# A new table of places for all steps of a four-batch kernel, and waits that every head-group load makes itself

## The chip, the core and the metric

The kernel runs on one core of a Trainium2 chip. Each engine of the core runs its own list of instructions in order: TensorE (PE, with its weight loads as PEld), VectorE (DVE), ScalarE (ACT), GpSimd (POOL) and SyncE (SP), which here only issues DMAs; ScalarE and GpSimd issue DMAs too. Engines meet by semaphores. The metric is the device time of one execution in microseconds (us).

## What is computed

Two layers, each of a cross-attention and a feed-forward part, over x of 4 batches x 256 rows x 128 columns and a context of 4 x 512 x 96. The reference, cut:

```
x = x + tanh(g_xattn[0]) * L0_xattn(layernorm(x), ctx)   # one head of 128, softmax over 512 keys
x = x + tanh(g_ffn[0])   * L0_ffn(layernorm(x))          # gate/up/down of 352, inputs and weights rounded to FP4 by blocks of 16
x = x + tanh(g_xattn[1]) * L1_xattn(layernorm(x), ctx)   # 16 heads of 8, softmax over 512 keys, then a two-layer MLP
x = x + tanh(g_ffn[1])   * L1_ffn(layernorm(x))          # 8 experts of 512, each row goes to the one with the highest router probability
```

## The kernel before

Each batch goes through three chains. **A** is the first cross-attention: ctxT, k0, aT, q0 and, for both row tiles t, the score step s0 or s1 (matmul, row maximum on VectorE, exponent on ScalarE), pT (transposes), pv (values; VectorE then writes x1). A also makes the keys and values of the second cross-attention: v0, k1, v1. **B** is the first feed-forward part (xq, gate, up, hq, hqT, down, where the xq and hq steps round to FP4 on VectorE and GpSimd) and the queries of the second cross-attention (c_stat, c_ln, cT, q1). **C** is the second cross-attention in four head groups g of four heads: eight score steps s{g}_{i} for the row maxima (TensorE into the two halves of psB, the maximum on VectorE), n_split and nT (the maxima, split in three and transposed), eight exponent steps e{g}_{i} (TensorE into the two halves of psA, the exponent on ScalarE) and values{g}; then the MLP (oT, outT, w1, w2) and the routing (d_stat, d_ln, dT, logit ... rank, dest). A name with a batch behind a dot, such as s0_0.1, is that step of that batch. After the last rank a plan is made and 15 tiles of rows pass through their experts.

For C the keys and queries are split into three bfloat16 parts. k1_rest and k1_last (GpSimd) with k1_mid (ScalarE) make the parts of k; q1_rest, q1_mid and q1_last those of q. SP stores them to DRAM (k1_store, q1_store, three DMAs each, line 458) and loads them back stacked, for each group one DMA into ks and one into qs (load0 to load3, line 466). n_move{g} (line 580) puts the split maxima under the stack of qs, for which the e steps wait. At the start of 13 steps ScalarE's queue also writes 650 KB of blank rows to DRAM, which the routing needs later.

What every engine does in which order comes from one table, PLACES. Each step has four numbers in it, one for each batch; all steps of all batches are sorted by them, and every engine walks this one list and runs its share of each step, with that share's waits. So a number moves a step on all the engines that have a share in it. An engine that waits for a share holds up all that stands behind it. SP's share of ctxT loads the context of the next batch.

On VectorE, a_ln of batch 0 is used for the zeroing of qs and ks and the constant bqs (lines 1629 to 1632), and w_scale to w_out quantize the weights of the feed-forward part.

The stretch from a load of group 0 to the loads of the others relies on the order: load0 waits for the stored parts, and the other loads, which stand behind it on SP, don't wait for them again.

Of the kernel before, what the change touches and what calls it, by code (L numbers as in the profile page):

```python
# [58 lines left out]
        (1, 32, 87, 148, "ctxT"), (3, 38, 92, 158, "k0"), (2, 36, 85, 175, "a_stat"), (4, 41, 93, 184, "a_ln"),  # L59
        (5, 48, 95, 190, "aT"), (0, 26, 28, 29, "w_scale"), (6, 51, 101, 203, "q0"), (7, 27, 177, 612, "w_norm"),  # L60
        (9, 54, 110, 224, "s0"), (8, 30, 62, 544, "w_magic"), (10, 39, 98, 165, "v0"), (11, 56, 112, 233, "pT0"),
        (12, 33, 136, 466, "w_add"), (17, 60, 122, 240, "pv0"), (13, 217, 298, 346, "w_sub"),
# [5 lines left out]
        (34, 84, 154, 285, "b_stat"), (37, 90, 149, 288, "b_ln"), (40, 99, 200, 294, "xq_amax"),  # L68
        (42, 102, 205, 305, "xq_inv"), (43, 103, 213, 314, "xq_exp"), (44, 104, 215, 318, "xq_magic"),
        (45, 105, 216, 320, "xq_add"), (49, 107, 219, 330, "xq_sub"), (50, 100, 228, 351, "xqT"),  # L70
# [7 lines left out]
        (89, 183, 319, 447, "c_stat"), (94, 189, 329, 451, "c_ln"), (96, 197, 335, 457, "cT"),  # L78
# [33 lines left out]
        (358, 496, 592, 656, "w2"), (361, 505, 593, 657, "d_stat"), (369, 509, 614, 653, "d_ln"),  # L112
        (377, 521, 619, 658, "dT"), (386, 526, 623, 659, "logit"), (391, 527, 625, 660, "equal"),
        (394, 528, 626, 661, "prefer"), (419, 529, 635, 662, "first"), (426, 530, 641, 663, "choose"),
        (431, 535, 642, 664, "route"), (440, 538, 644, 665, "gate"), (450, 557, 646, 666, "rank"),
        (476, 573, 627, 667, "dest"),],
}
# [78 lines left out]
def flamingo_kernel(nc, a):  # L196
    out = a["out"]
    with ExitStack() as ctx:
# [129 lines left out]
        b12 = room(F)[0:E]  # L328
# [1627 lines left out]
```

## Time and profile before

| | us |
|---|---|
| median of 3 runs (310.35 to 311.12) | 310.56 |
| profiled execution, first to last instruction (span) | 307.5 |
| median of the runs less the span | 3.06 |
| TensorE busy (share of the span) | 248.8 (81%) |
| VectorE busy | 198.2 (64%) |
| ScalarE busy | 160.5 (52%) |
| GpSimd busy | 97.1 (32%) |
| TensorE waiting for loads of qs, 6 waits | 12.1 |

Of the profiled execution only the span is given, and times in the trace count from its start. Busy times are means over stages with different limits: the weights and first batches until some 77 us, the four batches of C side by side until some 258 us, the experts after that. TensorE's clock has two levels, 1.2 and 2.4 GHz; the granted clock of a stretch is the mean as a share of the upper. TensorE's busy time holds 68 matmuls of no use (keep_busy) in the last batch and before the experts.

### The profile page before, as it was taken

How to read it: one execution, taken by the hardware profiler on the slowest of the kernel's cores; microseconds unless marked ns; L12 is line 12 of the kernel's file. 1: busy time of each engine (PE TensorE's matmuls, PEld its weight loads, DVE VectorE, ACT ScalarE, POOL GpSimd, SP SyncE). 2: the span in 40 equal slices, each digit the busy share in tenths (PEclk: the TensorE clock that was granted, in tenths of full speed). 3: DMA queues.
4: the chain of work that ended last, by engine and by line, in shares of the span. 5: the costliest groups of instructions: out<-in, count | busy, mean ns of one | idle time of the engine just before them, and what ended most of it. 6: DMA issues, size and time to landing. Idle time of an engine off the chain costs nothing.

```text
span 307.5 us, 7297 instructions
## 1 busy us (share of the span) xinstructions
PE 248.8 (81%) x2672; PEld 138.6 (45%) x2676; DVE 198.2 (64%) x521; ACT 160.5 (52%) x375; POOL 97.1 (32%) x224
## 2 busy tenths in 40 slices
PE   3169676668278896798999999999899987989983
PEld 1025422433125343154545555554544443469983
DVE  4695348853369996577989999579865113625532
ACT  2215473365123866275686778687658722136641
POOL 4101322471115451124335425422421031205544
PEclk9999799977869999599999999999999999899998
DMA  4528212249952067225103120520210100296740
GB/s 109 152 62 237 80 51 87 90 133 306 256 75 90 18 211 229 84 46 125 41 4 91 46 62 15 191 56 24 77 41 8 64 35 2 77 285 192 203 116 11
DMA packets 30112, 31.39 MB, mean 102 GB/s; under 512 B 5428, under 2 KB 25067, under 8 KB 30077
## 3 DMA queue, kind: packets, MB, share of 16 engines
q1 hardware_dynamic: 19693, 19.43, 23.5%
q10 hardware_dynamic: 9520, 9.90, 9.9%
q0 software_dynamic: 864, 1.59, 1.5%
q8 instruction: 22, 0.36, 0.5%
q14 instruction: 13, 0.11, 0.1%
HBM read 15.80 MB, written 15.42 MB: 102 GB/s over the span
## 4 chain that ended last, share of the span: by engine, by line
PE 37%; DVE 22%; DMA 12%; POOL 7%; issue 7%; ACT 7%; SPq 6%; POOLq 0%; DVEq 0%
DMA qs<-q_parts 8%; DVE nmx L1501 7%; PE psB L602 6%; PE psC L602 6%; PE psA L602 5%; PE psG L602 5%; PE psD L607 3%; PE psX L607 3%; PE psG L607 2%; DMA k_parts<-k1p 2%; POOL rstd L1725 2%; ACT pT L1178 2%; SPq L499 2%; SPq L458 1%; DMA pT<-row_dram 1%
## 5 line engine op out<-in xcount | busy, mean ns | idle before, releaser
L1501 DVE TENSOR_REDUCE nmx<-psB 128x1 f32<-128x512 f32 x128 | 82.6, 678 | 23.9 <-PE psB L602 23.3
L1178 ACT ACTIVATE pT<-psA 128x512 f32<-128x512 f32 x128 | 70.8, 598 | 14.6 <-PE psA L602 13.5
L602 PE MATMUL psB<-ks,qs 112*128 112x512 bf16 x128 | 46.8, 396 | 14.4 <-DMA qs<-q_parts 12.1
L602 PE MATMUL psA<-qs,ks 115*128 115x256 bf16 x256 | 44.7, 276 | 2.8 <-DMA qs<-nmT 1.6
L602 PEld LDWEIGHTS psA<-qs,ks 115*128 115x128 bf16 x256 | 21.0, 98 | 22.8 <-ACT pT L1178 8.3
L602 PE MATMUL psC<-pT,v_live 128*32 128x256 f32 x512 | 30.9, 382 | 0.3 <-ACT ou L1186 0.3
L602 PEld LDWEIGHTS psB<-ks,qs 112*128 112x128 bf16 x128 | 11.3, 97 | 36.2 <-DMA qs<-q_parts 14.7
L1931 POOL DMA_INDIRECT out_rows<-pT x15 | 14.7, 983 | 25.2 <-DVE pT L1614 23.7
L602 PEld LDWEIGHTS psC<-pT,v_live 128*32 128x32 f32 x512 | 15.5, 110 | 12.5 <-issue 3.6
L602 PE MATMUL psG<-k1p,onesb 128*128 128x512 bf16 x68 | 18.8, 406 | 0.3 <-issue 0.2
L1220 ACT ACTIVATE pT<-psA,b_tiles 128x128 f32<-128x128 f32 x32 | 9.1, 368 | 17.2 <-PE psA L602 17.2
L1112 ACT ACTIVATE p<-psD,nmx 128x512 f32<-128x512 f32 x8 | 5.5, 687 | 18.4 <-DVE nmx L1358 18.4
L1186 ACT COPY ou<-psC 128x256 f32<-128x256 f32 x16 | 5.9, 369 | 16.5 <-PE psC L602 16.5
L607 PE MATMUL psG<-guT,xqT 128*32 128x352 f32 x128 | 13.7, 503 | 0.5 <-DVE u L1379 0.5
L1876 POOL DMA_INDIRECT row_dram<-pay,desti x8 | 8.2, 1029 | 18.6 <-issue 13.1
L607 PE MATMUL psD<-k0T,q0T 128*32 128x512 f32 x64 | 11.1, 773 | 3.4 <-ACT q0T L1104 2.1
L1745 POOL TENSOR_TENSOR q_norm<-hid,q_inv 128x352 f32<-128x352 f32 x8 | 6.3, 786 | 21.7 <-DVE q_inv L1312 21.7
L1718 POOL TENSOR_TENSOR ve<-mv,eps_t 128x2 f32<-128x2 f32 x16 | 3.3, 207 | 30.2 <-DVE mv L1286 30.2
L1751 POOL TENSOR_TENSOR hid<-q_add,q_scale 128x352 f32<-128x352 f32 x8 | 6.3, 786 | 19.7 <-DVE q_add L1330 19.7
L1735 POOL CAST nmp<-nmx 128x8 bf16<-128x8 f32 x16 | 3.1, 195 | 28.9 <-DVE nmx L1501 28.9
L1725 POOL TENSOR_TENSOR rstd<-ve,neg_half 128x2 f32<-128x2 f32 x16 | 11.5, 717 | 0.0
L1768 POOL TENSOR_TENSOR k1r<-k1T,k1p 128x512 f32<-128x512 f32 x4 | 4.6, 1154 | 20.5 <-ACT k1p L1076 20.5
(225 smaller groups left out, 474.7 us busy)
## 6 DMA issues: line engine op xcount, KB each, us to landing
row_dram<-blank ACTq DMA_DIRECT2D x13, 650.0 KB, 5.0
ks<-k_parts SPq DMA_DIRECT2D x16, 192.0 KB, 3.2
w1s<-in_L_ffn_W SPq DMA_DIRECT2D x11, 256.0 KB, 3.0
pT<-row_dram SPq DMA_DIRECT2D x15, 130.0 KB, 2.8
k_parts<-k1p SPq DMA_DIRECT2D x4, 384.0 KB, 2.6
qs<-q_parts SPq DMA_DIRECT2D x16, 96.0 KB, 3.4
k_parts<-k1p SPq DMA_DIRECT2D x4, 256.0 KB, 3.1
w1s<-in_L_ffn_W ACTq DMA_DIRECT2D x4, 256.0 KB, 3.1
```

What stands on the lines that cost most here:

```text
L499: sp.dma_start(dst, src).then_inc(loaded, 16)
L602: return nc.tensor.matmul(o, l, r, start=start, stop=stop, **k)
L607: last = nc.tensor.matmul(o[32 * j:32 * j + 32, :], l[:, 32 * j:32 * j + 32], r, start=start, stop=stop, skip_group_check=True)
L1178: nc.scalar.activation(pT[:, o:o + 512], psA[:, (i % 2) * 512:(i % 2) * 512 + 512], ACT.Exp).then_inc(*probs.step(b, f"e{g}_{i}"))
L1186: nc.scalar.copy(ou[:, g * LQ:(g + 1) * LQ], psC[:, 0:LQ]).then_inc(*ou_ready.step(b, f"g{g}"))
L1220: nc.scalar.activation(slot(ehT, k, F, H_RING)[:, c * P:(c + 1) * P], up_bank(k, c), ACT.Gelu, bias=b1_tiles[:, k * FC + c:k * FC + c + 1] ...
L1501: nc.vector.tensor_reduce(nmx[:, col:col + 1], psB[:, (i % 2) * 512:(i % 2) * 512 + 512], AX_X, ALU.max, negate=True).then_inc(*maxima.ste ...
L1725: nc.gpsimd.tensor_tensor(rstd[:, o:o + NT], ve[:, o:o + NT], neg_half[:, :], ALU.pow).then_inc(*steps.step(b, f"{p}_rs"))
L1745: nc.gpsimd.tensor_tensor(q_norm[:, o:o + n].rearrange("p (n i) -> p n i", i=QB), src.rearrange("p (n i) -> p n i", i=QB), wide(q_inv[:, o ...
L1751: nc.gpsimd.tensor_tensor(dst.rearrange("p (n i) -> p n i", i=QB), q_add[:, o:o + n].rearrange("p (n i) -> p n i", i=QB), wide(q_scale[:, ...
L1876: nc.gpsimd.indirect_dma_start(row_dram[:, :], bass.IndirectOffsetOnAxis(desti[:, t:t + 1].bitcast(U32), 0), pay[:, t * PAY:(t + 1) * PAY] ...
L1931: nc.gpsimd.indirect_dma_start(out, bass.IndirectOffsetOnAxis(token, 0), slot(eo, k, D), None, bounds_check=T - 1, oob_is_err=False).then_ ...
```

## The change

All numbers of PLACES are new; the steps and their instructions stay the same. Of the table the diff shows the lines of a few steps that are named later. Two waits change with it: each load of a head group waits for the stored parts of k and q itself, and the first value step v0 waits for ScalarE's copy of ctxT, since v0.1 now stands ahead of k0.1, which waited for it before.

```diff
--- before.py
+++ after.py
@@ PLACES
...
-        (24, 68, 124, 433, "k1_mid"), (22, 82, 141, 278, "pv1"), (25, 31, 47, 117, "w_turn"),
-        (23, 106, 226, 489, "k1_last"), (15, 64, 169, 536, "k1_store"),],
+        (32, 290, 166, 78, "w_turn"), (15, 52, 226, 443, "k1_last"), (26, 48, 252, 497, "k1_store"),],
...
-        (120, 222, 331, 554, "load0"), (129, 244, 384, 512, "s0_0"), (130, 250, 399, 517, "s0_1"),
+        (126, 228, 413, 561, "load0"), (124, 238, 379, 505, "s0_0"), (125, 239, 388, 511, "s0_1"),
...
@@ load_group
-                    if g == 0:
-                        sp.wait_ge(kp_stored, 48 * (b + 1))
+                    sp.wait_ge(kp_stored, 48 * (b + 1))
                     if b:
                         sp.wait_ge(*scoresT.after(b - 1, f"e{g}_7"))
                     load_parts(sp, b, ks, k_parts, g, LK)
-                    if g == 0:
-                        sp.wait_ge(qp_stored, 48 * (b + 1))
+                    sp.wait_ge(qp_stored, 48 * (b + 1))
                     load_parts(sp, b, qs, q_parts, g, LQ)
@@ pe_steps, v0 and v1
                     if name == "v1":
                         pe.wait_ge(*kv_act.after(b, "k1a"))
-                    elif b:
-                        pe.wait_ge(*kv_act.after(b - 1, "v1"))
+                    else:
+                        pe.wait_ge(*aact.after(b, "ctxT"))
+                        if b:
+                            pe.wait_ge(*kv_act.after(b - 1, "v1"))
```

SP's list from the store of batch 0's q parts to the first load for C (q_parts<-q1p are the three DMAs of q1_store.0, k_parts<-k1p those of k1_store.1, ctx_in the load of ctxT.2, ks and qs those of load0.0). Before:

```order
L458 DMA q_parts<-q1p 128x3x256 [waits q1_parts_made]
L458 DMA q_parts<-q1p 128x2x256
L458 DMA q_parts<-q1p 128x256
L458 DMA k_parts<-k1p 128x3x512 [waits k1_parts_made]
L458 DMA k_parts<-k1p 128x2x512
L458 DMA k_parts<-k1p 128x512
L451 DMA ctx_in<-in_ctx 128x4x96 [waits a_pe]
L466 DMA ks<-k_parts 48x2048 [waits kp_stored]
L466 DMA qs<-q_parts 48x1024 [waits qp_stored]
```

The same place with the change:

```order
L457 DMA k_parts<-k1p 128x3x512 [waits k1_parts_made]
L457 DMA k_parts<-k1p 128x2x512
L457 DMA k_parts<-k1p 128x512
L450 DMA ctx_in<-in_ctx 128x4x96 [waits a_pe]
L457 DMA q_parts<-q1p 128x3x256 [waits q1_parts_made]
L457 DMA q_parts<-q1p 128x2x256
L457 DMA q_parts<-q1p 128x256
L465 DMA ks<-k_parts 48x2048 [waits kp_stored]
L465 DMA qs<-q_parts 48x1024 [waits qp_stored]
```

The store of batch 1's k parts and the context load have moved from between the q store and the load to ahead of the q store. The loads behind load0.0 stood in the order load2, load1, load3 and now stand as load3, load2, load1.

SP's list a batch later (qs<-nmT are n_move steps of batch 0, the q store is q1_store.1, the k store k1_store.2, the load load0.1). Before:

```order
L580 DMA qs<-nmT 3x4x256 [waits maxima_copied] x2
L458 DMA q_parts<-q1p 128x3x256 [waits q1_parts_made]
L458 DMA q_parts<-q1p 128x2x256
L458 DMA q_parts<-q1p 128x256
L458 DMA k_parts<-k1p 128x3x512 [waits k1_parts_made]
L458 DMA k_parts<-k1p 128x2x512
L458 DMA k_parts<-k1p 128x512
L580 DMA qs<-nmT 3x4x256 [waits maxima_copied]
L466 DMA ks<-k_parts 48x2048 [waits scoresT_ready,kp_stored]
L466 DMA qs<-q_parts 48x1024 [waits qp_stored]
```

The same place with the change:

```order
L577 DMA qs<-nmT 3x4x256 [waits maxima_copied] x2
L457 DMA q_parts<-q1p 128x3x256 [waits q1_parts_made]
L457 DMA q_parts<-q1p 128x2x256
L457 DMA q_parts<-q1p 128x256
L465 DMA ks<-k_parts 48x2048 [waits scoresT_ready,kp_stored]
L465 DMA qs<-q_parts 48x1024 [waits qp_stored]
L577 DMA qs<-nmT 3x4x256 [waits maxima_copied]
L457 DMA k_parts<-k1p 128x3x512 [waits k1_parts_made]
L457 DMA k_parts<-k1p 128x2x512
L457 DMA k_parts<-k1p 128x512
```

The load has moved ahead of n_move2.0 and of the k store, to directly behind the q store.

TensorE's list at the first score steps of C (psX<-ctxT,wk is k1.2, psD<-v,p0T pv0.2, psG<-guT,xqT up1.1, psB<-ks,qs s0_0.0 and s0_1.0, psD<-k0T,q0T s1.2, psD<-ident,p pT0.2). Before:

```order
L607 MATMUL psX<-ctxT,wk 32x512 x4
L607 MATMUL psD<-v,p0T 32x128 x16
L607 MATMUL psG<-guT,xqT 32x352 x4
L602 MATMUL psB<-ks,qs 128x512 x2
L607 MATMUL psD<-k0T,q0T 32x512 x4
```

The same place with the change:

```order
L604 MATMUL psX<-ctxT,wk 32x512 x4
L604 MATMUL psG<-guT,xqT 32x352 x4
L610 MATMUL psD<-ident,p 128x128 x4
L604 MATMUL psD<-v,p0T 32x128 x16
L604 MATMUL psD<-k0T,q0T 32x512 x4
L599 MATMUL psB<-ks,qs 128x512 x2
```

s1.2 has moved ahead of the first two score steps, and pT0.2 and pv0.2 behind up1.1.

## Rows read from the trace of the kernel before

**Rows 1.** Stretches: us, busy (instructions) of PE, PEld, DVE, ACT, POOL, clock, DMA share, GB/s

```profile
77.00:86.00 9.00, 2.08 (x49) 1.14 (x42) 2.54 (x8) 1.89 (x4) 1.66 (x2) 0.81 0.97 236
86.00:100.00 14.00, 12.37 (x164) 6.03 (x165) 12.01 (x31) 4.13 (x10) 5.33 (x12) 0.88 0.33 77
100.00:120.00 20.00, 18.45 (x196) 8.44 (x194) 18.76 (x45) 15.91 (x36) 8.63 (x25) 1.00 0.44 141
120.00:140.00 20.00, 16.16 (x177) 6.96 (x169) 12.54 (x35) 9.48 (x20) 2.53 (x4) 0.83 0.38 98
...
140.00:240.00 100.00, 94.63 (x1056) 50.32 (x1055) 81.67 (x204) 70.99 (x155) 34.85 (x97) 1.00 0.21 62
```

**Rows 2.** Timeline, TensorE around the first hole: start, us, what [idle before <-releaser]

```profile
75.29 0.66 PE L613 MATMUL psD<-ident,p 128*128 128x128 f32 x4 [0.61 <-ACT p L1112]
...
78.22 0.78 PE L607 MATMUL psG<-guT,xqT 128*32 128x352 f32 x8
85.92 1.03 PE L602 MATMUL psB<-ks,qs 112*128 112x512 bf16 x2 [6.92 <-DMA qs<-q_parts]
86.88 1.94 PE L607 MATMUL psD<-k0T,q0T 128*32 128x512 f32 x8
```

**Rows 3.** Timeline, SP's DMA issues before and in the first hole

```profile
73.36 2.37 SPq L458 DMA_DIRECT2D q_parts<-q1p  x3
75.78 2.95 SPq L458 DMA_DIRECT2D k_parts<-k1p  x3
...
80.67 0.41 SPq L466 DMA_DIRECT2D qs<-q_parts  x1
```

**Rows 4.** Timeline, GpSimd: k1_last of batch 1, q1_last of batch 0

```profile
65.75 1.16 POOL L1774 TENSOR_TENSOR k1p<-k1r,k1p 128x512 bf16<-128x512 f32 x1
...
72.66 0.67 POOL L1786 TENSOR_TENSOR q1p<-q1r,q1p 128x256 bf16<-128x256 f32 x1 [2.16 <-ACT q1p L1086]
```

**Rows 5.** Timeline, VectorE: x1 of batch 2's first row tile

```profile
78.56 0.35 DVE L1372 SCALAR_TENSOR_TENSOR x_all<-psD,rt,x_in 128x128 f32<-128x128 f32 x1 [0.28 <-PE psD L607]
```

**Rows 6.** Page, DMA issues: count, KB each, median us from issue to landing

```profile
row_dram<-blank ACTq DMA_DIRECT2D x13, 650.0 KB, 5.0
...
qs<-q_parts SPq DMA_DIRECT2D x16, 96.0 KB, 3.4
...
q_parts<-q1p SPq DMA_DIRECT2D x4, 192.0 KB, 2.1
```

**Rows 7.** Timeline, SP's DMA issues before the second hole

```profile
112.18 1.45 SPq L458 DMA_DIRECT2D q_parts<-q1p  x3
115.93 1.55 SPq L458 DMA_DIRECT2D k_parts<-k1p  x3
...
119.56 0.92 SPq L466 DMA_DIRECT2D qs<-q_parts  x1
```

**Rows 8.** Timeline, TensorE: s0.3 before, the waits in, and s1.3 behind the second hole

```profile
113.48 1.06 PE L607 MATMUL psD<-k0T,q0T 128*32 128x512 f32 x8
...
122.01 0.39 PE L602 MATMUL psA<-qs,ks 115*128 115x256 bf16 x2 [1.58 <-DMA qs<-nmT]
124.66 0.61 PE L602 MATMUL psB<-ks,qs 112*128 112x512 bf16 x1 [2.26 <-DMA qs<-q_parts]
125.19 1.94 PE L607 MATMUL psD<-k0T,q0T 128*32 128x512 f32 x8
```

**Rows 9.** Timeline, TensorE: s1_0.1

```profile
141.60 0.39 PE L602 MATMUL psB<-ks,qs 112*128 112x512 bf16 x1 [1.37 <-DMA qs<-q_parts]
```

**Rows 10.** Timeline, ScalarE: d_ln of batch 3

```profile
257.20 0.88 ACT L1023 ACTIVATE pay<-pay,shift,rstd 128x128 f32<-128x128 f32 x2 [3.96 <-POOL shift L1728]
```

**Rows 11.** Timeline, VectorE at the start: w_scale's first step, the zeroing of qs and ks

```profile
9.39 1.32 DVE L1446 TENSOR_REDUCE pT<-pT 128x70 f32<-128x1120 f32 x1 [4.25 <-DMA pT<-in_L_ffn_w_down]
...
12.29 1.76 DVE L1629 MEMSET qs<- 115x2048 uint32 x1 [0.38 <-issue]
14.85 3.47 DVE L1630 MEMSET ks<- 115x4096 uint32 x1 [0.80 <-issue]
```

More of the change, by code:

```diff
@@ L58 @@
     "A": [
[L59 to L62, printed above, removed]
[5 rows of a table removed]
-        (34, 84, 154, 285, "b_stat"), (37, 90, 149, 288, "b_ln"), (40, 99, 200, 294, "xq_amax"),
-        (42, 102, 205, 305, "xq_inv"), (43, 103, 213, 314, "xq_exp"), (44, 104, 215, 318, "xq_magic"),
-        (45, 105, 216, 320, "xq_add"), (49, 107, 219, 330, "xq_sub"), (50, 100, 228, 351, "xqT"),
[7 rows of a table removed]
-        (89, 183, 319, 447, "c_stat"), (94, 189, 329, 451, "c_ln"), (96, 197, 335, 457, "cT"),
[33 rows of a table removed]
[L112 to L116, printed above, removed]
+        (1, 27, 75, 144, "ctxT"), (2, 30, 80, 152, "k0"), (5, 34, 76, 141, "a_stat"), (3, 31, 81, 153, "a_ln"),
[7 rows of a table added]
+        (33, 79, 150, 272, "b_stat"), (28, 86, 170, 283, "b_ln"), (37, 92, 168, 292, "xq_amax"),
+        (38, 93, 176, 297, "xq_inv"), (39, 94, 185, 302, "xq_exp"), (40, 95, 189, 306, "xq_magic"),
+        (43, 96, 194, 309, "xq_add"), (44, 97, 197, 315, "xq_sub"), (42, 90, 202, 329, "xqT"),
[7 rows of a table added]
+        (84, 165, 300, 434, "c_stat"), (87, 180, 308, 442, "c_ln"), (88, 184, 316, 454, "cT"),
[33 rows of a table added]
+        (369, 488, 610, 654, "w2"), (372, 525, 625, 655, "d_stat"), (401, 537, 642, 664, "d_ln"),
+        (390, 499, 619, 656, "dT"), (398, 526, 626, 657, "logit"), (399, 527, 627, 658, "equal"),
+        (408, 528, 628, 659, "prefer"), (422, 529, 644, 660, "first"), (423, 530, 645, 661, "choose"),
+        (439, 557, 646, 662, "route"), (440, 558, 647, 663, "gate"), (441, 559, 648, 665, "rank"),
+        (504, 562, 641, 667, "dest"),],
 }
```

83 rows, old and new, of the table PLACES are left out of this document.

## The prediction

> **What bounds the kernel now.** I read the table of stretches first, because the share of busy time over the whole span mixes stages with different limits. From 140 to 240 us TensorE is busy 94.63 of 100 us at a granted clock of 1.00, the upper of its two levels (2.4 GHz; the lower is 1.2): that stretch is packed, and an order can win there at most the 5.4 us that are idle [rows 1]. Two stretches ahead of it are not packed. From 77 to 86 us TensorE works 2.08 of 9 us while the DMA engines are 0.97 busy, and the clock is at a mean of 0.88 from 86 to 100 us; from 120 to 140 us it works 16.16 of 20 us at a mean of 0.83 [rows 1].
>
> Then the timelines say what ends each hole. In the first, TensorE's last work before it ends at 79.00 (78.22 + 0.78), and s0_0.0 (the first score step of batch 0 in stage C) starts at 85.92, after 6.92 us of waiting for the load of qs [rows 2]. SP shows why the load is late: it issued the store of batch 0's q parts at 73.36, then for 2.95 us the store of batch 1's k parts, then a context load, and the first load of qs only at 80.67 [rows 3]. The k parts of batch 1 had been ready since 66.91 (65.75 + 1.16) [rows 4]; they stood behind the q store in SP's list, and the load that TensorE wanted stood behind both. The load then took 5.25 us, against a median of 3.4 [rows 3, 6].
>
> The second hole has the same pattern with batch 1: the q store is issued at 112.18, then SP waits for batch 2's k parts and stores them at 115.93, and the load of qs leaves at 119.56, to end TensorE's wait at 124.66 [rows 7, 8]. The scale step behind k1_store.2, n_move2.0, is late for the same reason and costs the wait of 1.58 at 122.01 [rows 8]. A third, small hole: s1_0.1 waits 1.37 us for its load, which stood on SP behind n_move3.0 [rows 9].
>
> **The change, part by part. SP's list, first hole.** k1_store.1 and ctxT.2 now stand ahead of q1_store.0, and the four loads stand directly behind it. That works only if k1's last part is made early: k1_last.1 moves on GpSimd from behind xq_inv.1 to directly behind k1_rest.1, so it no longer ends at 66.91 but in the fifties, and the store's bytes leave the crowded stretch. Besides, q1_mid.0 on ScalarE no longer stands behind v0.2 and q0.2, for which GpSimd waited 2.16 us [rows 4]; xqT.1 still stands ahead of it, so I take 1.3 of these. Load side: q1_store.0 at 72.1, its three issues 2.37 [rows 3], landing 2.1 [rows 6], the issue of qs 0.41 [rows 3], landing 3.4 [rows 6]: about 80.3.
>
> TensorE's side is later, since s1.2 and what it needs now stand ahead of s0_0.0. pT0.2 and pv0.2 move behind up1.1, and v0.2, about as long as pv0.2, takes the latter's place ahead of it; so up1.1 ends 0.66 earlier than 79.00, at 78.3 [rows 2]. From pT0.2's start to the end of x1 it took 3.62 us (75.29 to 78.56 + 0.35) with a gate step and k1.2 in between [rows 2, 5]; without these I take 3.0, so 81.3, and s1.2 at the upper level 1.06 [rows 8]: s0_0.0 starts at about 82.4, TensorE's order ending last and not the load. VectorE has the hq steps of batch 1 in that time, which before stood between its score maxima.
>
> So the first hole gives 85.92 - 82.4 = 3.5 us, the 1.06 of s1.2 that is then done, and the clock: 0.12 of 14 us short of full means 3.4 us at the lower level, half of it lost, 1.7. Together 6.3 us. s1.2 itself shows it: 1.94 at 86.88, against 1.06 at 113.48 [rows 2, 8].
>
> **Second hole.** Load0.1 now stands directly behind q1_store.1, and k1_store.2 behind load0.1 and n_move2.0. From the q store's issue to the landing it took 12.5 us (112.18 to 124.66) [rows 7, 8]; without the 3.75 us until k1_store.2 (112.18 to 115.93), its issues of 1.55 and its bytes I count 7.4: about 1.5 of issues, 2.1, 0.4, 3.4 [rows 6, 7]. The wait that is to go is 1.58 + 2.26 = 3.84, covered by 5.1 us. The clock: 0.17 of 20 us short is 6.8 us at the lower level, less the 2.26 of waiting 4.5, half of it lost, 2.3. That is 6.1; the two ends are 3.84 (the clock still falls) and 6.1; I take 5.0. The added wait is load0.1's for the stored q parts, 2.1 us on SP; queued behind it is n_move2.0, and behind that the exponent steps e2 of batch 0. Before, n_move2.0 stood behind a store that came 3.75 us late, so it wins as well.
>
> **The waits of the loads.** Groups 1 to 3 now wait for the stored parts themselves. In this order a load of group 0 stands ahead of them in every batch, so SP finds the waits met: nothing. v0's new wait for ScalarE's copy of ctxT is needed since v0.1 moves ahead of k0.1, which waited for the same copy: nothing.
>
> **Third hole and the ends.** Load1.1 moves ahead of n_move3.0: 1.0 of the 1.37. At the end d_ln.3 (0.88 us on ScalarE at 257.20 [rows 10]) moves behind the route step: at best 0.9 earlier, but e2_0.3 and its fellows move behind the last scores, so I take 0. At the start the two zeroing steps (1.76 and 3.47 us with 0.80 between) move ahead of w_scale, where VectorE waited 4.25 us for the weights [rows 11]; they overrun that wait by about 2 us, which delays a_stat.0; but s0.0's maximum then no longer stands behind them, and s1.0 moves ahead of v1.0. I take 0, with ends of -2 and +2.
>
> **What comes next.** From 100 to 120 us VectorE is busy 18.76 of 20 us, TensorE 18.45 [rows 1]. Once the holes are closed, work that shifts forward meets these, so not all arrives: I take 2.0 off. Sum: 6.3 + 5.0 + 1.0 - 2.0 = 10.3 us. The span is 307.5 us and the median of the runs 310.56; I take the sum off the median and leave the 3.06 around the span alone: 300.3 us.
>
> **Rivals. A, the transfers stay slow.** The loads of batch 0 move into 74 to 80 us, while ScalarE's queue writes blank rows (650 KB each [rows 6]). If store and load each take the 5.25 us seen at 80.67, then s0_0.0 starts at 74.4 + 5.25 + 0.41 + 5.25 = 85.3, 2.9 later than forecast, and the clock falls again, 1.7: 304.9 us. For it speak the 0.97 of the DMA engines [rows 1]; against it, that the k store has left that stretch. The Trainium skill ("DMA: Bandwidth & Descriptors", section "Queues, rings and completion order") says that each DMA engine takes turns, packet by packet, between the queue rows that have work; by that rule SP's load would share the engines evenly with the blank rows, as in A, and the time would be 304.9. The trace shows only the sum of both queues, so it doesn't decide. Chance 0.15.
>
> **B, slower.** The new table also deals the e and s steps anew in the packed stretch. Each passes through two PSUM banks, so a step waits for the reader two steps back. There are 12 head groups in batches 1 to 3; if each loses more than 10.3 / 12 = 0.86 us by this, the gain is gone; at 1.1 us each the loss is 13.2 and the time 313.5. For it: TensorE is 95% busy there, so the order has more to lose than to win. Against it: the new table keeps the two-and-two pattern, and ScalarE and VectorE have slack. Chance 0.07. **C**, half of that, cancels the gain down to no change: 310, chance 0.04. **D**, the packed stretch gives some of its 5.4 us too, and the clock comes back wholly: 6.3 + 6.1 + 1.4 + 2 = 15.8, or 294.8 us; chance 0.14.
>
> **How the numbers follow.** The forecast has 0.60. Its own ends are 297.5 and 303.5. The range reaches to A and D: 294.8 to 305.5, leaving out B, C and the tails, some 0.2. Faster by over 0.3% (about what a measurement can tell from no change): forecast, A and D, 0.89; within 0.3% 0.04; slower 0.07.
>
> **What would show it.** s0_0.0 starting near 82, preceded by s1.2 on TensorE and not by a wait for qs; SP storing batch 1's k parts before 60 us; no wait over 1 us for qs between 110 and 125; a granted clock of 0.95 or more from 86 to 140. The prediction is wrong if s0_0.0 still waits for qs, or if TensorE's idle time from 130 us to the end of the last score step grows by more than 5 us.

## The result, and the profile after

The changed kernel takes 293.88 us (median of 4 runs, 292.81 to 294.97) against 310.46 beside it (4 runs, 307.48 to 311.12): a ratio of 0.949, interval 0.943 to 0.955. The forecast was 300.3 us, its range 294.8 to 305.5. The sign and the place of the gain were right; it is 16.6 us instead of 10.3, and the time lies 0.9 us outside the range. Here and below, ratios leave out runs that lie over 1.5% above the fastest of the same kernel, and medians are over all runs.

The table of stretches after, with the columns of [rows 1]:

```profile
77.00:86.00 9.00, 7.02 (x118) 2.98 (x106) 7.89 (x21) 2.71 (x5) 3.48 (x4) 1.00 0.80 187
86.00:100.00 14.00, 11.76 (x135) 6.01 (x131) 13.65 (x37) 7.80 (x19) 5.25 (x15) 1.00 0.16 52
100.00:120.00 20.00, 19.42 (x232) 9.22 (x235) 18.37 (x42) 14.22 (x33) 7.82 (x21) 1.00 0.73 224
120.00:140.00 20.00, 19.94 (x277) 11.19 (x269) 18.21 (x50) 14.35 (x32) 6.31 (x16) 1.00 0.24 66
140.00:240.00 100.00, 95.70 (x1031) 49.23 (x1029) 74.59 (x190) 69.65 (x151) 32.98 (x86) 1.00 0.20 55
```

From 77 us on the granted clock is 1.00, where it was 0.81, 0.88 and 0.83; from 77 to 86 us TensorE works 7.02 us instead of 2.08, from 120 to 140 us 19.94 instead of 16.16. The packed stretch is as packed as before.

TensorE at the first hole (timeline, as [rows 2]):

```profile
81.26 1.08 PE L604 MATMUL psD<-v,p0T 128*32 128x128 f32 x32 [0.77 <-ACT p0T L1117]
83.43 1.06 PE L604 MATMUL psD<-k0T,q0T 128*32 128x512 f32 x8 [1.09 <-DVE x_all L1371]
84.43 0.61 PE L599 MATMUL psB<-ks,qs 112*128 112x512 bf16 x2
```

s1.2 (the second line) stands ahead of s0_0.0 (the third), which waits for no load: TensorE's own order ends last, as the forecast has it, but 2.0 us later than its 82.4. SP's issues (timeline, as [rows 3] and [rows 7]):

```profile
54.38 1.56 SPq L457 DMA_DIRECT2D k_parts<-k1p  x3
...
72.74 2.29 SPq L457 DMA_DIRECT2D q_parts<-q1p  x3
75.07 1.19 SPq L465 DMA_DIRECT2D ks<-k_parts  x1
79.75 0.30 SPq L465 DMA_DIRECT2D qs<-q_parts  x1
...
107.75 1.45 SPq L457 DMA_DIRECT2D q_parts<-q1p  x3
109.32 0.38 SPq L465 DMA_DIRECT2D ks<-k_parts  x1
110.52 0.31 SPq L465 DMA_DIRECT2D qs<-q_parts  x1
110.88 0.74 SPq L577 DMA_DIRECT2D qs<-nmT  x1
```

The k store of batch 1 left at 54.38. From the q store's first issue to the issue of qs, which waits for the stored parts, it took 7.0 us at the first hole (72.74 to 79.75), and 2.8 at the second (107.75 to 110.52). TensorE's six waits for qs, 12.1 us before, are gone from the list of waits.

### The profile page after: what moved, and what is told of

It is laid out like the page before. It is cut to its first block, busy times and chain, and to the rows that moved or that the text cites. A ratio compares the mean times of both kernels' runs of the same rounds, so it can differ in the third digit from the quotient of the medians.

```text
span 293.2 us, 7314 instructions
## 1 busy us (share of the span) xinstructions
PE 244.3 (83%) x2676; PEld 136.8 (47%) x2676; DVE 198.3 (68%) x521; ACT 159.8 (55%) x375; POOL 98.9 (34%) x224
## 3 DMA queue, kind: packets, MB, share of 16 engines
q10 hardware_dynamic: 9520, 9.90, 10.3%
## 4 chain that ended last, share of the span: by engine, by line
PE 65%; DVE 17%; ACT 8%; issue 5%; POOL 3%; POOLq 0%; ACTq 0%; DVEq 0%
PE psC L599 12%; PE psA L599 11%; PE psB L599 11%; PE psG L599 7%; PE psG L604 6%; PE psX L604 6%; PE psD L604 6%; DVE nmx L1500 4%; ACT pT L1177 2%; PE psX L854 2%; DVE ks L1629 1%; POOL rstd L1724 1%; PE psD L610 1%; POOL q_norm L1744 1%; DVE q_exp L1315 1%
## 5 line engine op out<-in xcount | busy, mean ns | idle before, releaser
L599 PE MATMUL psB<-ks,qs 112*128 112x512 bf16 x128 | 42.8, 384 | 3.5 <-DVE nmx L1500 2.9
L599 PE MATMUL psA<-qs,ks 115*128 115x256 bf16 x256 | 43.7, 274 | 1.0 <-ACT pT L1177 0.4
L599 PEld LDWEIGHTS psA<-qs,ks 115*128 115x128 bf16 x256 | 20.7, 98 | 22.3 <-ACT pT L1177 10.7
L599 PEld LDWEIGHTS psC<-pT,v_live 128*32 128x32 f32 x512 | 15.3, 110 | 13.2 <-issue 4.0
L1724 POOL TENSOR_TENSOR rstd<-ve,neg_half 128x2 f32<-128x2 f32 x16 | 12.5, 783 | 0.0
L604 PE MATMUL psD<-v,p0T 128*32 128x128 f32 x256 | 9.5, 294 | 2.6 <-ACT p0T L1117 2.6
L610 PE MATMUL psD<-ident,ln_a 128*128 128x128 f32 x8 | 1.9, 319 | 11.7 <-ACT ln_a L1022 11.7
```

The costliest lines, as they stand in the source:

```text
L599: return nc.tensor.matmul(o, l, r, start=start, stop=stop, **k)
L604: last = nc.tensor.matmul(o[32 * j:32 * j + 32, :], l[:, 32 * j:32 * j + 32], r, start=start, stop=stop, skip_group_check=True)
L1724: nc.gpsimd.tensor_tensor(rstd[:, o:o + NT], ve[:, o:o + NT], neg_half[:, :], ALU.pow).then_inc(*steps.step(b, f"{p}_rs"))
```

## The experiments

Times "in the trace" are starts on TensorE in the one profiled execution of each kernel; values0.0 is the first value step of batch 0, values3.3 the last of batch 3. Since these executions differ ahead of the holes, q1.0 (the q1 matmul of batch 0) stands beside them.

| kernel | q1.0 | s0_0.0 | values0.0 | values3.0 | values3.3 | span | median, us |
|---|---|---|---|---|---|---|---|
| before | 67.33 | 85.92 | 110.64 | 148.92 | 245.28 | 307.5 | 310.46 |
| b_hole1 | 69.47 | 84.32 | 111.45 | 150.25 | 246.45 | 307.9 | 306.49 |
| b_hole1e | 67.80 | 82.76 | 107.47 | 145.16 | 242.44 | 304.2 | 308.15 |
| b_hole2 | 67.41 | 86.04 | 112.19 | 143.91 | 239.98 | 302.1 | 304.24 |
| b_holes | 67.52 | 81.78 | 106.50 | 138.19 | 234.26 | 296.1 | 299.16 |
| after | 68.50 | 84.43 | 105.71 | 136.55 | 232.67 | 293.2 | 293.88 |
| after_again | 67.11 | 83.05 | 104.34 | 135.18 | 231.31 | 292.5 | 294.46 |
| a_nohole1 | 66.38 | 86.43 | 107.47 | 138.32 | 234.64 | 294.9 | 297.84 |
| a_nohole2 | 68.20 | 84.15 | 105.44 | 140.52 | 236.65 | 297.1 | 299.50 |
| a_early | 63.46 | 79.39 | 100.68 | 131.52 | 228.05 | 289.3 | 292.11 |
| a_both | 64.19 | 78.66 | 99.49 | 130.33 | 226.45 | 286.7 | 289.94 |

The kernel before had medians from 309.1 to 310.5 us beside these.

### The two holes alone, in the kernel before

The first hole: k1_last.1 early on GpSimd, and q1_store.0 behind k1_store.1 and the context load, directly ahead of load0.0 (b_hole1).

```diff
-        (23, 106, 226, 489, "k1_last"), (15, 64, 169, 536, "k1_store"),],
+        (23, 67.5, 226, 489, "k1_last"), (15, 64, 169, 536, "k1_store"),],
...
-        (114, 206, 341, 483, "q1_last"), (35, 168, 304, 531, "q1_store"),],
+        (114, 206, 341, 483, "q1_last"), (87.5, 168, 304, 531, "q1_store"),],
```

> The kernel before with one thing of the new table: k1_last.1 directly behind k1_rest.1 on GpSimd, and q1_store.0 behind k1_store.1 and the context load, directly ahead of load0.0, on SP. Theory (the store of the q parts is slow for as long as the blank writes of ScalarE's queue run, as in the changed kernel, where it took 7 us from issue to the qs load): s0_0.0 starts at 83.5 to 84.5 instead of 85.92, the clock falls a little less, gain 1.5 to 3 us, ratio 0.990 to 0.995. Rival (the step of the forecast: the queue order was the whole cause, 2.1 us for the store and 3.4 for the load): qs is there at about 80.5, s0_0.0 starts by 81.5, gain 5 us or more, ratio 0.984 or less.

Ratio 0.992 (0.986 to 0.997), 3.5 us between the medians, where 1.5 to 3 were expected. Its profiled execution is the longest of its twelve (309.78 us) and lost 2 us ahead of the hole (q1.0 at 69.47). In it s0_0.0 comes 14.85 behind q1.0 instead of 18.59, but at values0.0 only 1.3 us of these 3.7 are left: the clock is lower for longer behind the hole, as shown below. So the place is read from b_hole1e as well.

The second hole: load0.1 directly behind q1_store.1, then n_move2.0, then k1_store.2 (b_hole2); and both edits together (b_holes).

```diff
-        (23, 106, 226, 489, "k1_last"), (15, 64, 169, 536, "k1_store"),],
+        (23, 106, 226, 489, "k1_last"), (15, 64, 214.5, 536, "k1_store"),],
...
-        (120, 222, 331, 554, "load0"), (129, 244, 384, 512, "s0_0"), (130, 250, 399, 517, "s0_1"),
+        (120, 168.3, 331, 554, "load0"), (129, 244, 384, 512, "s0_0"), (130, 250, 399, 517, "s0_1"),
```

> The kernel before with the second hole's order alone: load0.1 directly behind q1_store.1, then n_move2.0, and only then k1_store.2. Theory (the second hole was worth more than the forecast's 5.0, since the waits of 3.84 us go, the clock of 0.83 from 120 to 140 comes back to 1.00, and nothing is given back later): gain 5 to 7.5 us, ratio 0.976 to 0.984. Rival (the packed stretch behind it takes a part back, as the forecast's -2.0 had it): gain 3 us or less, ratio 0.990 or more.

> Both edits of the two runs above together; the rest of the table as before. Theory (the gain of the changed kernel is that of the two holes, and the new dealing of the steps in the packed stretch is worth nothing): 8 to 11 us, ratio 0.964 to 0.974, the rest to the changed kernel's 16.6 from s1.2 done ahead, the end of the MLP stage and the experts. Rival (the new dealing of the score and exponent steps carries half of it): 5 us or less, ratio 0.984 or more.

b_hole2: 0.979 (0.970 to 0.988), as expected. In the trace values0.0 is 1.55 later than before, values3.0 5.0 earlier: 6.6 for the hole, more than the forecast's upper end of 6.1. b_holes: 0.965 (0.956 to 0.974), 10.9 us, as expected. In the trace values0.0 is 4.1 earlier, values3.0 10.7, values3.3 11.0: 4.1 for the first hole, 6.6 for the second, and nothing is given back in the hundred microseconds behind them. Two edits of the table, on SP and GpSimd alone, give two thirds of the change. TensorE in b_holes:

```profile
81.78 1.03 PE L602 MATMUL psB<-ks,qs 112*128 112x512 bf16 x2 [3.30 <-DMA qs<-q_parts]
...
130.88 0.39 PE L602 MATMUL psB<-ks,qs 112*128 112x512 bf16 x1 [1.44 <-DMA qs<-q_parts]
```

The second line is the third hole, which these two edits leave. Counted from q1.0, the changed kernel is 1.8 ahead of b_holes at values0.0, where s1.2 and pT0.2 stand in the hole, and gains another 0.85 to values3.0, where the third hole is closed. From values3.0 to values3.3 it takes 96.1 us in both and 96.4 before: in the packed stretch the new dealing of the e and s steps is worth almost nothing, either way.

### The same, undone in the changed kernel

k1_last.1 and k1_store.1 late again (a_nohole1); k1_store.2 ahead of n_move2.0 and load0.1 again (a_nohole2):

```diff
-        (32, 290, 166, 78, "w_turn"), (15, 52, 226, 443, "k1_last"), (26, 48, 252, 497, "k1_store"),],
+        (32, 290, 166, 78, "w_turn"), (15, 85.5, 226, 443, "k1_last"), (26, 100.3, 252, 497, "k1_store"),],
```

```diff
-        (32, 290, 166, 78, "w_turn"), (15, 52, 226, 443, "k1_last"), (26, 48, 252, 497, "k1_store"),],
+        (32, 290, 166, 78, "w_turn"), (15, 52, 226, 443, "k1_last"), (26, 48, 179.5, 497, "k1_store"),],
...
-        (126, 228, 413, 561, "load0"), (124, 238, 379, 505, "s0_0"), (125, 239, 388, 511, "s0_1"),
+        (126, 241.5, 413, 561, "load0"), (124, 238, 379, 505, "s0_0"), (125, 239, 388, 511, "s0_1"),
```

> The changed kernel with the first hole's order undone in part: k1_last.1 again behind xq_inv.1 on GpSimd, and k1_store.1 between q1_store.0 and load0.0 on SP. Theory (the k store's issues and bytes stand ahead of the load): the qs load leaves 1.5 to 3 us later than at 79.75, s0_0.0 starts at 86 to 87.5 instead of 84.43, the time is 1.5 to 3.5 us longer than the changed kernel's. Rival (the q store's landing ends last in any case and hides the k store): under 0.5 us longer.

> The changed kernel with the second hole's order undone: k1_store.2 directly behind q1_store.1, load0.1 behind n_move2.0. Theory (this order is what made the second hole, worth 7.5 us): a wait for the loads of 2 us or more returns between 110 and 125 and the clock falls behind it; 5 to 8 us longer than the changed kernel. Rival (k1_last.2 is now early enough on GpSimd, so the store does not wait long): under 2 us longer.

a_nohole1: 297.84 us, on four runs from 293.5 to 300.8, too few and too far apart for a ratio; in the trace s0_0.0 comes 20.05 behind q1.0 instead of 15.93, so 4.1 are lost (3.9 at values0.0). Of these the load's way has only 0.8, not the 1.5 to 3 expected: its qs left SP 12.0 behind q1.0 (at 78.41), in after 11.2 (79.75), and s0_0.0 waited for no load. ScalarE's timeline has the cause:

```profile
80.38 0.59 ACT L1074 COPY k1T<-psX 128x512 f32<-128x512 f32 x1 [3.48 <-DMA k_parts<-k1p]
```

The k1 step of batch 2 waits until the store of batch 1's k parts has read them, and pT0.2's copy, for which TensorE waits 3.19, is behind it on ScalarE. This second way from the late k store to TensorE is in the kernel before too, beside the hole, and neither the forecast nor my expectation named it:

```profile
82.65 0.58 ACT L1075 COPY k1T<-psX 128x512 f32<-128x512 f32 x1 [5.45 <-DMA k_parts<-k1p]
```

a_nohole2: 0.975 (0.966 to 0.985) against before; 5.0 us above after_again's median (5 to 8 expected), 3.9 in the trace at the end. TensorE:

```profile
120.71 1.03 PE L599 MATMUL psB<-ks,qs 112*128 112x512 bf16 x2 [2.66 <-DMA qs<-q_parts]
```

The wait and the lower clock (0.91 from 120 to 140) return with the order. So both holes hang on SP's order, the first in the changed kernel through k1's wait more than through the load. At values0.0, counted from q1.0, the first is worth 4.3 us in b_holes, 3.6 in b_hole1e, 3.9 in a_nohole1 and 1.3 in b_hole1; in the medians 1.5 (b_hole1e against b_early) to 5.1 (b_holes against b_hole2). The second costs less here than the 6.6 that b_hole2 gains, its wait being 2.66 instead of the 3.84 before.

### What the clock costs behind the first hole

Unused matmuls on TensorE ahead of s0_0.0's wait for qs, in the kernel before: 90 (b_fill), then 180 (b_fill2).

```diff
+        def fill(n):
+            for _ in range(n):
+                mm(psC[:, 0:P], onesb[:, :], onesb[:, :])
...
+            fill_first("s0_0", 0, 90)
```

fill_first puts so many of them ahead of the named step in the batch given.

> The kernel before with 90 matmuls of 128 columns (bf16, results not used, a PSUM bank that nothing uses yet) on TensorE ahead of s0_0.0's wait for qs, so that the first hole is filled with work and not closed. Theory of the clock (idle time in the hole costs a second time through the lower clock behind it): s0_0.0 still starts at 85.9 to 86.2, the granted clock from 86 to 100 is 1.00 instead of 0.88, gain 1 to 2 us, ratio 0.993 to 0.997. Rival (VectorE's maxima set the pace behind the hole, the clock is worth nothing there): gain under 0.4 us.

> The kernel before with 180 unused matmuls instead of 90 ahead of s0_0.0's wait for qs, so that the filling reaches to about 85.5 us; with 90 it ended at 82.2, and the clock fell to 0.50 from 86 to 92 all the same. Theory (the clock falls behind idle time on TensorE): granted clock 86 to 100 of 0.97 or more, and from s0_0.0 to values0.0 1.5 to 2 us less than the 24.7 of the kernel before. Rival (VectorE sets the pace there, and the lower clock costs nothing): under 0.5 us less.

TensorE from 84 to 92 us in b_fill, b_fill2 and before (us, busy, granted clock, DMA share, GB/s):

```profile
84.00:92.00 8.00, 6.62 (x53) 0.59 0.41 61
```

```profile
84.00:92.00 8.00, 7.30 (x108) 1.00 0.66 105
```

```profile
84.00:92.00 8.00, 5.33 (x45) 0.66 0.58 86
```

90 were too few in the profiled execution: they ended at 82.2, TensorE idled for 2.58 us, and the clock fell all the same. The median is 3.9 us lower (0.992, 0.988 to 0.996), but the profile does not show where: values0.0 is at 110.58, as before. It shows the longest of the twelve runs, 308.36 us, at the lowest mean clock of them, 0.962; the others have 0.966 to 0.983, where the kernel before has 0.930 to 0.968 beside them. So the gain goes with a higher clock, but no trace shows in which stretch. 180 reach over the hole and keep the clock at 1.00; they overrun it (s0_0.0 at 89.14), so the median is that of before (1.000, 0.995 to 1.006), but from s0_0.0 to values0.0 it takes 23.4 us (89.14 to 112.55) instead of 24.7. In the profiled execution of before, the clock behind the first hole is thus worth 1.3 us; the forecast had 1.7. How long the lower level lasts there differs between executions. Before and b_hole1, from the start of s0_0.0 (columns as above):

```profile
85.92:89.42 3.50, 3.50 (x12) 0.50 0.75 111
```

```profile
84.32:92.32 8.00, 7.34 (x57) 0.50 0.51 74
```

From s0_0.0 to values0.0 it takes 24.7 us in the one and 27.1 in the other (26.2 in b_hole2, with 0.50 for 7.8 us), so the price runs from 1.3 to 3.7. The start of s0_0.0 does not show in it: in b_holes that comes 4.3 us sooner behind q1.0 than before, the clock is 0.52 for 3.5 us, and it takes 24.7 too.

### The end

> The changed kernel with d_ln.3 back ahead of dT.3 on ScalarE. Theory (the 1.1 us that the MLP and routing stage gained are this move): 0.8 to 1.1 us longer than the changed kernel. Rival (they came from elsewhere in that stage, as the forecast's 0 for this move has it): under 0.4 us longer.

d_ln.3 of a_tail is put back ahead of dT.3 (664 becomes 655.5 in the table). TensorE's logit step before, in after, and in a_tail:

```profile
258.39 0.61 PE L602 MATMUL psX<-wrc,dT 128*128 128x8 f32 x4 [1.31 <-ACT dT L1203]
```

```profile
244.71 0.61 PE L599 MATMUL psX<-wrc,dT 128*128 128x8 f32 x4 [0.25 <-ACT dT L1202]
```

```profile
244.21 0.61 PE L599 MATMUL psX<-wrc,dT 128*128 128x8 f32 x4 [1.31 <-ACT dT L1202]
```

From values3.3 to rank.3, the stage's last step, it takes 14.91 us before, 14.90 in a_tail, and 13.83 in after and after_again. So the 1.1 us are this move; in the medians (294.79 against 293.88 and 294.46) they can hardly be seen.

### The start, and the spread from run to run

> The changed kernel once more, without an edit, beside the others of this call, for the spread of its own runs. Theory (the kernels differ from run to run in the stretch before 70 us, where the same q0T/k0T matmuls take 1.93 us up to some point and 1.06 behind it, and that point lies between 25 and 48 us in the profiles so far): runs from 292 to 299, median 294 to 296. Rival (this kernel is steadier than the one before): all runs within 2 us of 293.9.

Runs from 293.6 to 296.5, median 294.46, as expected: 0.953 (0.947 to 0.959). The kernel before spreads further, from 305.6 to 314.5 over all comparisons.

The zeroing steps back behind w_scale (a_start: a_ln's 3 becomes 5.5); 38 unused f32 matmuls ahead of aT.0 (a_early):

> The changed kernel with the two zeroing steps of VectorE back behind w_scale and a_stat of batch 0, as before the change. Theory (they overrun the wait for the weights by 2 us, and of that about 1.2 us still stand at q1.0): s0.0's maximum starts 2 to 2.5 us earlier than 24.30, q1.0 about 1 us earlier than 68.50, and the whole 1 to 2 us shorter than the changed kernel. Rival (s0.0's maximum then stands behind the zeroing again, or the lost time is taken up by the transfers of the first hole): within 0.5 us of the changed kernel.

> The changed kernel with 38 matmuls of 128 columns (f32, ident by ident, results not used) on TensorE ahead of aT.0, where it waits 10.3 us for the first normalised rows. Theory (the work from 18 to 32 us runs at the lower of the two levels since TensorE had been idle, and all behind it starts later for it): q1.0's matmul starts 3 to 5 us earlier than 68.50, the median 3 to 5 us shorter than the changed kernel's beside it, and its runs closer together. Rival (VectorE's weights and the first hole's transfers set the pace there): under 1 us.

a_start: 296.69 us, 0.962 (0.954 to 0.969): longer, not shorter (three runs near 295, three from 298.2 to 298.9, of which the longest is the profiled one); s0.0's maximum starts at 23.11, 1.2 earlier and not 2. a_early: 292.11 us, 0.946 (0.940 to 0.952), 2.4 below after_again and not 3 to 5, though q1.0 comes 3.65 earlier; its runs, 291.0 to 293.7, lie hardly closer together. TensorE in a_start, then in a_early:

```profile
24.67 1.11 PE L610 MATMUL psD<-ident,p 128*128 128x128 f32 x4 [3.79 <-ACT p L1111]
...
29.90 1.94 PE L604 MATMUL psD<-k0T,q0T 128*32 128x512 f32 x8 [0.54 <-DVE x_all L1371]
```

```profile
23.49 0.66 PE L610 MATMUL psD<-ident,p 128*128 128x128 f32 x4 [1.69 <-ACT p L1127]
...
26.56 1.07 PE L604 MATMUL psD<-k0T,q0T 128*32 128x512 f32 x8 [0.54 <-DVE x_all L1387]
```

The same matmuls take 1.94 in the one and 1.07 in the other. In a_start TensorE works at the lower level until past 41 us (v0.1 takes 1.94 at 41.28), and q1.0 comes at 73.02. The zeroing ahead of the weights does not only delay s0.0's maximum; it moves TensorE's idle time from behind s0.0 (3.79 us in a_start, 1.69 in after_again) to ahead of aT.0 (6.51 and 10.43). Three more runs test that: the filling in the kernel before (b_early, 24 matmuls), with the first hole's order (b_hole1e), and with the zeroing back (a_start_early).

> The kernel before with 24 unused matmuls (f32, ident by ident, 128 columns) on TensorE ahead of aT.0, where it waits 6.39 us. Theory (the runs of the kernel before lie as far apart as 306 to 313 since the point differs from which TensorE works at its upper level in the first 48 us): median 2 to 3 us below that of the kernel before, the runs within 4 us of each other. Rival (the spread comes from the transfers of the holes): median within 1 us, spread as before.

> The same filling, and the first hole's order alone as in the earlier run of it, whose profiled execution lost 2 us ahead of the hole. Theory: s0_0.0 starts 3.5 to 4.5 us earlier against q1.0 than the 18.6 of the kernel before, and values0.0 4 us earlier against q1.0 than its 43.3; median 3 to 5 us below the run with the filling alone. Rival (the store stays slow under the blank writes): 1.5 us or less.

> The changed kernel with both: the two zeroing steps of VectorE back behind w_scale and a_stat, and 24 unused f32 matmuls ahead of aT.0. Theory (the zeroing ahead of the weights does cost time, and the run without it was longer only because TensorE stayed at its lower level until 48 us in it): 1 to 2.5 us below the 292.1 of the run with the filling alone. Rival (the zeroing's place costs nothing): within 0.5 us of it.

b_early: 309.64 us, 1.002 (0.998 to 1.005), with the spread as it was (306.7 to 314.8): my account of the spread falls. Its profiled execution, the second longest of the twelve (311.33 us), shows the filling's gain lost at once (TensorE, columns as above):

```profile
20.00:30.00 10.00, 7.01 (x92) 0.70 0.81 216
30.00:40.00 10.00, 7.70 (x83) 0.50 0.07 24
```

The filling raises the level (s0.0 takes 1.06 instead of 1.94), and TensorE then idles 2.73 and 2.43 us around s0.0 and falls again. In b_hole1e, one of the quicker runs and the same up to there, the clock is 0.83 in both stretches, and q1.0 comes at 67.80, no earlier than the 67.33 of before. a_start_early: 295.14 us, 3.0 above a_early and not 1 to 2.5 below; in its profiled execution (298.16 us) pv0.0 takes 1.93 behind an idle time of 4.66 that ends at 24.68. Only with the change's order (1.69) does the raised level last in a trace. What makes the kernel before spread over some 9 us stays open.

b_hole1e: 308.15 us, 1.5 below b_early, as its rival has it and not the 3 to 5 expected; against before its ratio is 0.998 (0.994 to 1.002), which tells no gain. In the trace, the second shortest of its twelve runs, s0_0.0 comes 15.0 behind q1.0 instead of 18.6, as expected. Its qs left at 80.14, only 0.5 earlier than in [rows 3], and landed in 2.6 us instead of 5.25 (TensorE's wait ends at 82.76). The DMA queues, q1 with SP's transfers and q10 with ScalarE's, tell the two apart (packets, MB, share of the 16 engines). Before, from 80.67 to 85.92:

```profile
q1 hardware_dynamic: 807, 0.99, 97.2%
```

In b_hole1e, from 80.00 to 81.00:

```profile
q1 hardware_dynamic: 1, 0.00, 0.1%
```

Before, SP's own transfers filled the engines and no blank row was on its way; in b_hole1e, whose SP issued neither the k store nor the context load just ahead, they stood idle when the load left.

### A version that beats both

Unused bf16 matmuls in the idle times ahead of aT.2, cT.0, q1.0 and xqT.1 as well (a_warm); with those of a_start_early (a_best); with those of a_early, the order as changed (a_both). The lines of a_both:

```diff
+            fill_first("aT", 2, 22)
+            fill_first("aT", 0, 38, ident)
+            fill_first("cT", 0, 56)
+            fill_first("q1", 0, 10)
+            fill_first("xqT", 1, 24)
```

> The changed kernel with unused matmuls of 128 columns (bf16) in TensorE's idle times ahead of aT.2, cT.0, q1.0 and xqT.1 (22, 56, 10 and 24 of them), between 64 and 71 us, behind which the granted clock falls to 0.50 from 67 to 76 us. Theory (that idle time is what lowers the clock, and the work from 71 to 78 us is then twice as quick): granted clock 60 to 77 at 0.95 or more instead of 0.70, s0_0.0 1 to 3 us earlier against q1.0, median 1 to 3 us shorter than the changed kernel's. Rival (s0_0.0 waits for the loads of batch 0 in place of TensorE's own work): s0_0.0 then stands behind a wait for qs, under 0.7 us.

> The changed kernel with the zeroing steps back, the 24 early unused matmuls, and those ahead of aT.2, cT.0, q1.0 and xqT.1 too. Theory (the gains of the separate runs add up: 2.3 + 1 to 2 + 1.5): 287.5 to 290 us. Rival (the first hole's store and load set the time of s0_0.0 once TensorE is quicker): no better than 290.5, with s0_0.0 behind a wait for qs.

> The changed kernel, its zeroing steps where the change put them, with both fillings: 38 unused f32 matmuls ahead of aT.0, and 22, 56, 10 and 24 unused bf16 ones ahead of aT.2, cT.0, q1.0 and xqT.1. Theory (the zeroing ahead of the weights moves TensorE's idle time to where the early filling covers it, so that the clock does not fall at 23 us as it did with the zeroing back; then both gains add up): granted clock 1.00 in every stretch to 77 us, q1.0 near 63.5, median 289 to 290.5. Rival (the store and load of batch 0 or the next idle time takes the gain): 291 us or more.

a_warm: 292.91 us, 0.948 (0.941 to 0.954), as expected, with s0_0.0 14.5 behind q1.0 instead of 15.9. a_best: 291.64 us, 0.946 (0.942 to 0.950), where the gains don't add: the clock falls at 23 us, and s0_0.0 waits 0.52 us for qs, as its rival has it. a_both: 289.94 us, 0.941 (0.935 to 0.946), as expected, 4.5 below the median of after_again. TensorE from 60 to 77 us in after_again, then in a_both:

```profile
60.00:77.00 17.00, 12.04 (x125) 0.70 0.70 224
```

```profile
60.00:77.00 17.00, 14.76 (x235) 1.00 0.69 225
```

In a_both the clock falls later instead, to a mean of 0.82 from 77 to 86 us.

## Why the prediction was wrong, step by step

The terms against after_again, whose start coincides with before's (q1.0 at 67.11 and 67.33; against after, with q1.0 at 68.50, the first line would be 4.9 and the sum 14.3):

| term | forecast, us | trace, us |
|---|---|---|
| first hole with start (at values0.0) | 6.3 | 6.3 |
| second and third hole (values0.0 to values3.0) | 6.0 | 7.4 |
| packed stretch (values3.0 to values3.3) | -2.0 | 0.2 |
| the end | 0 | 1.0 |
| sum | 10.3 | 15.0 |

**The first hole** came out as forecast, partly by luck. s0_0.0 starts 2.9 us earlier, not 3.5, and from there to values0.0 it takes 3.4 us less (21.3 instead of 24.7), where 1.06 + 1.7 were counted: 1.3 for the clock by b_fill2, 1.06 for s1.2, and 1.1 that no run accounts for. The load side was to be there at 80.3 and came later, since the store took long: 4.5 us were counted from the q store's issue to that of qs, 7.0 were needed. Here rival A was right on the store and wrong on the load. Its 5.25 us came from SP's own transfers and not from blank rows (97.2% for q1 and nothing for q10, above); and when the load left in b_hole1e, at 80.14, no blank row was on its way any more. On the store the trace does show the queues apart, other than the prediction says. In after, from 76.50 to 78.50:

```profile
q10 hardware_dynamic: 571, 0.59, 100.6%
q1 hardware_dynamic: 9, 0.00, 0.6%
```

The last DMA of the q store, 6.0 us from issue to landing, is out in that time and the engines are with the blank rows. In b_hole1e, from 76 to 77 us, both queues move packets, 215 of q10 and 198 of q1. The Trainium skill's rule of taking turns packet by packet ("DMA: Bandwidth & Descriptors", section "Queues, rings and completion order") agrees with the 215 and 198 there. In after SP's queue gets almost nothing for 2 us; whether its packets stood ready then, and how many packets of the profile make one turn, the trace doesn't show. TensorE's side: up1.1 ended at 78.5 in after_again (forecast 78.3), and from there to s1.2 it took 3.55 us instead of 3.0. s0_0.0 at 83.05 is 0.65 late.

**The second hole** is where one size was off: 5.0 was chosen between ends of 3.84 and 6.1, by half of the clock's return. Both experiments on it show 6.6, with the clock at 1.00 from 120 to 140 us. The end with the clock should have been taken. Of the 7.4 this leaves 0.85 for the third, a little under its 1.0 (1.44 are waited in b_holes).

**The step that failed** is "What comes next": I took 2.0 off since VectorE is busy 18.76 of 20 us from 100 to 120 us. Nothing is given back: b_holes, with the old order behind the holes, keeps its 10.7 at values3.0 to the end, and the changed kernel gains 0.2 from values3.0 to values3.3. With the change VectorE is busy 18.37 of those 20 us, no more than before, and TensorE works 19.42 instead of 18.45. A high busy share between the holes said nothing on the work that follows them. Of the 6.3 us that the forecast missed, 2.2 are this term, 1.4 the second and third hole, 1.0 the end, and 1.6 the way from trace to time.

**The end** was set to 0 although the row showed the path: d_ln.3 stood ahead of dT.3 on ScalarE with 0.88 us [rows 10], and logit's wait for dT.3, 1.31 before, is 0.25 without it. I let an argument about e steps, far from there, cancel it.

**From trace to time.** The rest of the 16.6, 1.6 us, is most likely which executions were drawn. The 3.06 "around the span" was no constant: each run of after has 1.7 to 1.8 (294.97 less 293.2), and no run here that has both over 2.3. By these the profiled execution of before stood for 309.2 to 309.8, an estimate, 0.8 to 1.3 under the median from which I subtracted. A range from terms of a few tenths had no room for runs that differ by 9 us.

What was to be seen: s1.2 ahead of s0_0.0, yes; s0_0.0 near 82, 83.05 and 84.43; batch 1's k store before 60, yes (54.38); no wait for qs from 110 to 125, yes; a clock of 0.95 or more from 86 to 140, yes. Neither sign of being wrong came: s0_0.0 waits for no load, and TensorE's idle time does not grow (from 140 to 240 us it is 4.3 us, and was 5.4). Of the rivals, B and C didn't come; D had the nearest sum (294.8), but with 2 us from the packed stretch, which gave 0.2. C's price was not half of B's: half of 13.2 us would make 306.9, not 310.

## What to carry to other kernels

Where a load that an engine waits for stands on its queue behind a store of other data, moving that store takes most of what a whole new schedule does: both stores together gave 10.9 of some 16 us here; look too for what waits for the store itself. Don't take off a give-back without a row of the work behind the hole, and when a wait is closed, count the whole clock's return if no idle time is left there. Before removing idle time from one place, look at which idle time it moves to: the order with the later first step has the lower median, with the filling (292.1 against 295.1) and without (294.5 against 296.7).

## What the runs showed of the hardware

- The column of the granted clock doesn't show all of TensorE's level: in a_start it is 1.00 from 20 to 30 us, while pv0.0 takes 1.93 there and the same step of other batches 1.08. The duration of the same matmul is the safer reading.
- Unused matmuls raise the level, but it falls again behind the next idle time: idle times of 2.43 to 4.66 us ending at 23 to 25 us were followed by the lower level in b_early, b_hole1e, a_start_early and a_best, the 1.69 in a_early and a_both was not.
- Behind the same hole the lower level lasted 3.5 us before and at least 8 us in b_hole1, and the same work took 24.7 and 27.1 us; with the hole filled it took 23.4.
- The store of the q parts took 7.0 us from its issue until SP issued the load that waits for it, beside blank writes of 650 KB, and 2.8 without them. The load behind it landed in 2.6 us in b_hole1e with the engines idle when it left; before, behind other transfers of its own queue (97.2% of the engines), it took 5.25. How long it takes beside blank writes no run shows.
